# First attention's last turned rows ahead of the weights' sum, and the keys' squares on ScalarE

## The chip, the cores and the metric

One Trainium2 chip; the kernel runs as one program on 8 cores, each of which computes 128 rows of one sequence (4 sequences of 256 rows, two cores each) without talking to the others. The metric is the device time of the slowest core, in microseconds: 126.03 is the median of 3 runs (125.64 to 126.32). About 0.5%, or 0.63 us, is what a measurement of this kernel can tell from no change.

## The reference

Two gated layers on x (4 x 256 x 256), each with a cross attention and a feed-forward part, in float32:

```python
x = x + tanh(g_xattn[0]) * attention0(layernorm(x), ctx, ctx)      # 16 heads of 16, 4 key groups, rms-normed, rotary, causal
x = x + tanh(g_ffn[0])   * ffn0(layernorm(x))                      # ternary weights, rows quantised to 8 bits, gelu
x = x + tanh(g_xattn[1]) * attention1(layernorm(x), ctx)           # latent attention, 16 heads
x = x + tanh(g_ffn[1])   * ffn1(layernorm(x))                      # 64 experts of width 64, best 8, and a shared one

# attention0: k = rms_norm(ctx) * k_norm_w; q = rms_norm(q) * q_norm_w; softmax(q k^T / 4) v, then @ w_out.T
# ffn0: wq = clip(round(w / mean|w|), -1, 1) * mean|w|, for w1 (1024 x 256) and w2 (256 x 1024)
#       xq = round(x * 127 / max|x|) * max|x| / 127, by row
```

The change lies in attention0 and in the start of ffn0, which needs the mean of the absolute values of w1 and of w2 before it can round them.

## The kernel before, in words

Each engine has an order of work written out by hand; semaphores connect the orders, and an instruction that waits holds up all that stands behind it on its engine. `own(...)` also waits for the instruction itself.

**Start.** SyncE's queue loads x (L482), queries_in (L483), the mask, the first weights to be folded (`fold_raw`, L487), w1 and w2 (`w_raw`, L490, L491) and the rest; ScalarE's loads keys_in and the identity (L693, L694). VectorE takes the variance of x (L1340 to L1343; `a_var`), then the keys' sums of squares `ksq` (L1345, L1346), their variance (L1347, L1348; `k_var`), then the centred queries `xn` (L1351) and their rotation (L1356, L1359). ScalarE takes the roots of both variances (L698, L700), then tanh of the gates (L702). GpSimd multiplies and rotates the keys (L541 to L548) and scales them with the root (L552).

**First attention.** The 16 heads go in 4 sets of 4. For each set TensorE computes scores (L981), VectorE masks them and takes maxima (L1378), ScalarE takes exponentials (L725), TensorE turns them (L992), VectorE copies one half of the turned rows out of PSUM (L1385) and ScalarE the other (L732), and TensorE takes the rows' sums and the products with the values (L1008; `one_strips` are the sums, `v_strips` the values). Sets 0 and 1 share one bank of sums and values, sets 2 and 3 another. VectorE inverts the sums of a pair of sets (L1392), multiplies (L1396; `oT_sb`), TensorE does the output projection (L1053), VectorE the residual add (L1431; `x1_done`) and the centring `xn` (L1439).

**Weights' sums.** The absolute values of w1 and w2 are summed in three shares: GpSimd makes |w| of a part and folds it (L566 to L575; `w_folded`), VectorE reduces that fold (`sum_absolutes`, L1406), and ScalarE sums the rest (`absolutes`, L742). TensorE adds over partitions (`weight_sum`, L1032; n = 0 is w1, n = 1 is w2), VectorE makes mean and scale (`weight_scale`, L1411, L1413), GpSimd rounds (w1 L599, w2 L606), and ScalarE takes signs (L756), which gives the ternary weights of the feed-forward matmuls L1069 and L1093. The reduction of w1's part stands on VectorE in the loop over sets, before the first inverse and before the copy of set 3's turned rows; weight_sum(0) stands on TensorE before the sums of sets 2 and 3.

**Start of the feed-forward.** VectorE takes each row's maximum (L1444), step and scale (L1445, L1446) and rounds to `a_rnd` (L1447); TensorE turns it (L1061), VectorE copies it out as `aT` (L1450), and L1069 multiplies with w1q. The `folds` on TensorE (L889, L898) are products of weights of the second attention, used later; they stand between these steps, and ScalarE or VectorE copies them out.

Of the kernel before, what the change touches and what calls it, by code (L numbers as in the profile page):

```python
# [19 lines left out]
ALU = mybir.AluOpType  # L20
ACT = mybir.ActivationFunctionType
AX = mybir.AxisListType
# [10 lines left out]
KT = T // P  # L33
# [221 lines left out]
def flamingo_core(nc, x, keys_in, queries_in, consts, params, wout, w1, w2, fold_w, query_w, shared, experts, out):  # L255
# [7 lines left out]
    with ExitStack() as stack:  # L263
# [3 lines left out]
        def sem(name):  # L267
            return stack.enter_context(nc.semaphore(name))
# [20 lines left out]
        x_sb, kin, qin = sb("x_sb", [P, D]), sb("kin", [P, KINW]), sb("qin", [P, QINW])  # L289
        ctx_sb = kin[:, 0:KT * DC].rearrange("p (i d) -> p i d", d=DC)  # L290
# [5 lines left out]
        xn = sb("xn", [P, D])  # L296
# [8 lines left out]
        def param(name):  # L305
            for table, room in ((pars, par), (kins, kin), (qins, qin)):
                if name in table:
                    at, w = table[name]
                    return room[:, at:at + w]
# [49 lines left out]
        def spare_columns(n):  # L359

            return mout[:, n:n + 2].rearrange("p h c -> p (h c)")
# [68 lines left out]
        def across(a, n):  # L430
# [8 lines left out]
        e_in = [sem(f"e_in{q}") for q in range(QUADS)]  # L439
        dve_own, pool_own, act_own = sem("dve_own"), sem("pool_own"), sem("act_own")  # L440
        ones_ready, tg_ready = sem("ones_ready"), sem("tg_ready")
        k_var, k_root, a_var, a_root, strips_zero, v_ready = (
            sem(n) for n in ("k_var", "k_root", "a_var", "a_root", "strips_zero", "v_ready"))
        kr_ready, q_ready, kT_ready, keysT_sb, qT_ready, qT_sb_dve, qT_sb_act = (
            sem(n) for n in ("kr_ready", "q_ready", "kT_ready", "keysT_sb", "qT_ready", "qT_sb_dve", "qT_sb_act"))
        scores_ready, negmax_ready, exp_done, pT_ready, pT_sb_dve, pT_sb_act, sums_ready, pv_done = (
# [76 lines left out]
        def _(g):  # L523
# [49 lines left out]
            def fold_half(columns):  # L573
                w = columns.shape[-1] // 2
                return nc.gpsimd.tensor_tensor(columns[:, 0:w], columns[:, 0:w], columns[:, w:], ALU.add)  # L575

            def inverse_deviation(sum_ready, root_ready):

                g.wait_ge(sum_ready, 1)
                own(nc.gpsimd.tensor_scalar(var_eps[:], sq_sum[:], 1.0 / D, D * D * EPS, ALU.mult, ALU.add))  # L580
                last = nc.gpsimd.tensor_tensor(rstd[:], var_eps[:], minus_half[:], ALU.pow)
                last.then_inc(root_ready, 1)
# [9 lines left out]
            g.wait_ge(w2_in, 16)  # L592
            own(negative_part(spare_columns(6), w_raw[:, 1, 3 * q:4 * q]))
            half_absolutes(spare_columns(6), w_raw[:, 1, 3 * q:4 * q], spare_columns(2))
            fold_half(spare_columns(6)).then_inc(w_folded, 1)
            g.wait_ge(w_scale_ready, 1)
            for n in range(KD):
                cols = w_raw[:, 0, n * HID:(n + 1) * HID]
                nc.gpsimd.tensor_scalar(cols, cols, w_scale[:, 0:1], ROUND, ALU.mult, ALU.add).then_inc(w_rounded, 1)  # L599
            inverse_deviation(b_var, b_root)  # L600

            g.wait_ge(par_in, 16)
# [61 lines left out]
        def warm(func):  # L664

            n = len(warmed)
            warmed.append(func)
            nc.scalar.activation(table_warm[:, n:n + 1], ones[:, 0:1], func)  # L668
# [22 lines left out]
        def _(act):  # L691
# [2 lines left out]
            act.dma_start(c_sb[:, 0:P], consts[:, 0:P]).then_inc(ident_in, 16)  # L694
            act.wait_ge(ones_ready, 2)
            warm(ACT.Sqrt)
            act.wait_ge(a_var, 1)
            nc.scalar.activation(rk[:, 0:1], rkr[:, 0:1], ACT.Sqrt).then_inc(a_root, 1)  # L698
            act.wait_ge(k_var, 1)
# [185 lines left out]
        def _(pe):  # L885
# [56 lines left out]
            def folds(point):  # L942
                for n in range(folds_before(point), FOLDED[point]):
                    fold(n, point)
# [78 lines left out]
            def weight_sum(n):  # L1023
                pe.wait_ge(ones_ready, 3)
                pe.wait_ge(w_abs_act, n + 1)
                pe.wait_ge(w_abs_dve, n + 1)
                if n == 0:
                    pe.wait_ge(negmax_ready, QH)
                else:
                    pe.wait_ge(w_scale_ready, 1)  # L1030
                parts = slice(2 * n, 2 * n + 2)
                nc.tensor.matmul(bank[2][:, parts], mean_of[:], w_abs[:, parts], start=True, stop=True).then_inc(w_sum_ready, 1)  # L1032

            for s in range(SETS + 1):
# [8 lines left out]
                    sums_or_values(0, 1)  # L1043
                if s == 2:
                    values(1)
            weight_sum(0)
            for part in range(2):
                for s in range(2, SETS):
                    sums_or_values(s, part)
            pe.wait_ge(wout_in, 16)  # L1050
            for k in range(KD):
                pe.wait_ge(oT_sb, k + 1)
                last = nc.tensor.matmul(bank[1][:, 0:D], oT[:, k], wout_sb[:, k], start=(k == 0), stop=(k == KD - 1))  # L1053
            last.then_inc(wout_done, 1)
            weight_sum(1)
            folds("norm")


# [1 line left out]
            for k in range(KD):  # L1060
                last = nc.tensor.transpose(bank[6][:, k * P:(k + 1) * P], a_rnd[:, k * P:(k + 1) * P], ident)  # L1061
            last.then_inc(aT_ready, 1)
            folds("aT")
            pe.wait_ge(aT_sb, 1)
            pe.wait_ge(x1_done, 1)
# [270 lines left out]
        def _(dve):  # L1336
# [4 lines left out]
            own(nc.vector.bn_aggr(mv[:], stats[:]))  # L1341
            own(nc.vector.tensor_scalar(rkr[:, 0:1], mv[:, 1:2], 1.0 + EPS, EPS * EPS, ALU.mult, ALU.add))
            nc.vector.reciprocal(rkr[:, 0:1], rkr[:, 0:1]).then_inc(a_var, 1)  # L1343
            dve.wait_ge(kin_in, 16)
            own(nc.vector.tensor_tensor(ksq[:], ctx_sb, ctx_sb, ALU.mult))  # L1345
            own(nc.vector.tensor_reduce(rkr[:, 1:], ksq[:], AX.X, ALU.add))  # L1346
            own(nc.vector.tensor_scalar(rkr[:, 1:], rkr[:, 1:], 1.0 / DC, EPS, ALU.mult, ALU.add))  # L1347
            nc.vector.reciprocal(rkr[:, 1:], rkr[:, 1:]).then_inc(k_var, 1)  # L1348

            dve.wait_ge(qin_in, 16)  # L1350
            own(nc.vector.scalar_tensor_tensor(out=xn[:], in0=x_sb[:], scalar=mv[:, 0:1], in1=param("qw"),  # L1351
                                               op0=ALU.subtract, op1=ALU.mult))
            dve.wait_ge(a_root, 1)
            hw = HD // 2
            q3 = xn[:].rearrange("p (h d) -> p h d", d=HD)
# [31 lines left out]
            def invert_sums_of(c):  # L1387
                if c == 0:

                    dve.wait_ge(pv_done, 2)  # L1390
                dve.wait_ge(sums_ready, c + 1)
                own(nc.vector.reciprocal(psum_inv[:], sums_place(c)))  # L1392

# [10 lines left out]
            def sum_absolutes(n):  # L1404
                dve.wait_ge(w_folded, n + 1)
                nc.vector.tensor_reduce(w_abs[:, 2 * n + 1:2 * n + 2], spare_columns((4, 6)[n])[:, 0:D], AX.X, ALU.add  # L1406
                                        ).then_inc(w_abs_dve, 1)
# [8 lines left out]
            for s in range(SETS):  # L1416
                if s + 1 < SETS:
                    maxima(s + 1)
                if s == SETS - 1:
                    sum_absolutes(0)  # L1420
                    invert_sums_of(0)
                evacuate_pT(s)
                if s == 0:
                    copy_folds("scores")
            times_inverse(0)
            weight_scale(0)
            invert_sums_of(1)
            times_inverse(1)
            sum_absolutes(1)
            dve.wait_ge(wout_done, 1)  # L1430
            nc.vector.scalar_tensor_tensor(out=x_sb[:], in0=bank[1][:, 0:D], scalar=tg[:, 0:1], in1=x_sb[:],  # L1431
                                           op0=ALU.mult, op1=ALU.add, accum_out=x_sum[:]).then_inc(x1_done, 1)
# [5 lines left out]
            def centred(done):  # L1438
# [6 lines left out]
            own(nc.vector.tensor_scalar(step[:], maxc[:], 1.0 / 127.0, D * TINY * EPS ** 0.5 / 127.0, ALU.mult, ALU.max))  # L1445
            own(nc.vector.reciprocal(ascale[:], step[:]))  # L1446
            nc.vector.tensor_scalar(a_rnd[:], xn[:], ascale[:], ROUND, ALU.mult, ALU.add).then_inc(a_rnd_ready, 1)  # L1447
            weight_scale(1)
            dve.wait_ge(aT_ready, 1)
            nc.vector.tensor_scalar(aT[:].rearrange("p k t -> p (k t)"), bank[6][:, 0:D], -ROUND, None, ALU.add  # L1450
                                    ).then_inc(aT_sb, 1)
            dve.wait_ge(tg_ready, 1)
            dve.wait_ge(b_root, 1)
            own(nc.vector.tensor_scalar(adeq[:], step[:], rstd[:], w_mean[:, 0:1], ALU.mult, ALU.mult))
# [203 lines left out]
```

## Time and profile before

| | |
|---|---|
| median of 3 runs | 126.03 us (125.64 to 126.32) |
| the profiled execution, its own time | 125.58 us |
| its span on the slowest core (core 0) | 123.8 us |
| spans of the 8 cores | 122.7 to 123.8 us |
| granted TensorE clock | 0.999 to 1.000 of full |
| busy: TensorE, VectorE, ScalarE, GpSimd | 92%, 67%, 62%, 44% |

How to read the rows: times are us from the first instruction of the core. A row of the order in time gives start, duration, engine, line, operation, tile written <- tiles read, shape and count; in brackets the idle time of the engine ahead of it and what ended that. PE is TensorE's matmul, PEld its load of weights, DVE VectorE, ACT ScalarE, POOL GpSimd. Instructions of a kind that follow each other are merged into one row with their count, whose duration is then that of all.

### The profile page before, as it was taken

To read this page: it belongs to the slowest core of one execution; us is meant where nothing else is said; L and a number is where in the kernel's file an instruction comes from. 1 tells how busy PE (TensorE), PEld (TensorE's weight loads), DVE (VectorE), ACT (ScalarE), POOL (GpSimd) and SP (SyncE) were. 2 spreads that over 40 slices of the span, in tenths; PEclk is the share of its full clock that TensorE was granted. 3 is DMA by queue.
4 is the path that set the end of the run, shared out by engine and by line. 5 is a ranking of instruction groups with operands and counts; after the bars stand their busy time and mean duration, and the time that the engine had idled before them with its cause. 6 is when DMAs were issued, how large, how long until landed. Compare 5 with 4: busy or idle time off the path is not lost.

```text
span 123.8 us, 2602 instructions; the slowest of 8 cores (122.7 to 123.8 us)
## 1 busy us (share of the span) xinstructions
PE 113.8 (92%) x877; PEld 82.9 (67%) x879; DVE 83.3 (67%) x203; ACT 77.0 (62%) x190; POOL 54.5 (44%) x97
## 2 busy tenths in 40 slices
PE   5979897899799999999998999799999999999990
PEld 2436474664559787777765667576888888888880
DVE  0858985787872839689984742576498886888321
ACT  4347899596984263887754441493877767785420
POOL 5750798969502179699999980300000000000000
PEclk9999999999999999999999999999999999999999
DMA  4899999999999999999999999930000000000001
GB/s 109 154 312 294 313 349 303 297 343 326 316 325 336 319 331 336 299 330 345 316 347 329 316 312 304 300 131 4 3 0 0 0 0 0 5 0 0 0 0 42
DMA packets 6492, 25.21 MB, mean 204 GB/s; under 512 B 720, under 2 KB 1616, under 8 KB 6224
## 3 DMA queue, kind: packets, MB, share of 16 engines
q1 hardware_dynamic: 6192, 24.89, 63.1%
q10 hardware_dynamic: 288, 0.16, 0.5%
q8 instruction: 7, 0.11, 0.4%
q14 instruction: 5, 0.04, 0.1%
HBM read 24.92 MB, written 0.13 MB: 202 GB/s over the span
## 4 chain that ended last, share of the span: by engine, by line
PE 59%; POOL 18%; DMA 8%; DVE 7%; issue 2%; ACT 1%; SPq 1%; DVEq 0%
PE pair_bank L1279 18%; PE pair_bank L1304 11%; DMA w_raw<-w 8%; POOL own_low L427 6%; PE pair_bank L1130 4%; POOL own_cos L639 4%; POOL probs_all L645 4%; PE pair_bank L1293 3%; PE pair_bank L1233 2%; PE pair_bank L1224 2%; PE pair_bank L889 2%; PE pair_bank L1209 2%; PE pair_bank L898 2%; PE pair_bank L1147 2%; PE pair_bank L1197 2%
## 5 line engine op out<-in xcount | busy, mean ns | idle before, releaser
L1567 DVE TENSOR_TENSOR act_u<-silu,pair_bank 128x256 f32<-128x256 f32 x16 | 6.7, 421 | 9.0 <-ACT silu L857 8.2
L857 ACT ACTIVATE silu<-pair_bank,rstd 128x256 f32<-128x256 f32 (+1 forms) x17 | 7.8, 463 | 6.9 <-PE pair_bank L1279 6.8
L639 POOL TENSOR_TENSOR own_cos<-own_cos,partner_sin 128x384 f32<-128x384 f32 x8 | 8.0, 1003 | 6.9 <-DVE partner_sin L1509 6.9
L1130 PE MATMUL pair_bank<-hT,query_raw 128*128 128x128 f32 x64 | 8.7, 281 | 0.6 <-ACT hT L785 0.6
L867 ACT COPY actT<-pair_bank 128x256 f32<-128x256 f32 x16 | 6.0, 373 | 4.6 <-PE pair_bank L1293 3.6
L796 ACT ACTIVATE probs_all<-pair_bank,lneg 128x256 f32<-128x256 f32 x16 | 7.4, 469 | 2.1 <-DVE lneg L1513 1.7
L1130 PEld LDWEIGHTS pair_bank<-hT,query_raw 128*128 128x128 f32 x64 | 7.7, 191 | 1.4 <-issue 1.4
L427 POOL TENSOR_TENSOR own_low<-own_quads,w_high 128x256 fp32r<-128x256 f32 x12 | 8.5, 738 | 0.0
L725 ACT ACTIVATE probs_all<-masked,negmax 128x256 f32<-128x256 f32 x16 | 6.8, 496 | 2.4 <-DVE negmax L1378 2.4
L949 PE MATMUL pair_bank<-filler 128*128 128x512 bf16 x23 | 6.8, 449 | 1.4 <-POOL filler L525 1.3
L645 POOL TENSOR_SCALAR probs_all<-probs_all,linv 128x256 f32<-128x256 f32 x16 | 7.5, 488 | 0.1
L1525 DVE COPY probsT_all<-pair_bank 128x512 f32<-128x512 f32 x8 | 5.5, 688 | 3.0 <-PE pair_bank L1209 3.0
L1513 DVE TENSOR_REDUCE lneg<-pair_bank 128x2 f32<-128x512 f32 x8 | 5.5, 692 | 2.8 <-PE pair_bank L1197 2.7
L1570 DVE TENSOR_TENSOR act_w<-act_u,comb 128x256 f32<-128x256 f32 x16 | 6.8, 425 | 0.6
L804 ACT COPY q_heads<-pair_bank 128x256 f32<-128x256 f32 x8 | 3.0, 376 | 6.7 <-PE pair_bank L1130 6.6
L1378 DVE CUSTOM_DVE_ANT_0 masked<-pair_bank,c_sb 128x256 f32<-128x256 f32 x16 | 5.8, 421 | 1.9 <-PE pair_bank L981 1.9
L668 ACT ACT_TABLE_LOAD x4 | 5.1, 1283 | 1.7 <-PEq L1650 1.6
L1506 DVE TENSOR_TENSOR own_cos<-pair_bank,c_sb 128x384 f32<-128x384 f32 x8 | 4.5, 557 | 2.5 <-PE pair_bank L1154 2.1
L1293 PE MATMUL pair_bank<-c_sb,act_w 128*128 128x128 f32 x32 | 6.2, 274 | 0.0
L1304 PE MATMUL pair_bank<-fold_raw,actT 128*128 128x256 f32 x24 | 6.2, 379 | 0.0
L889 PEld LDWEIGHTS pair_bank<-fold_raw 128*128 128x128 f32 x32 | 4.2, 190 | 2.6 <-issue 1.9
L889 PE MATMUL pair_bank<-fold_raw 128*128 128x128 f32 x32 | 5.6, 297 | 0.2 <-DMA fold_raw<-fold_w 0.2
(248 smaller groups left out, 319.6 us busy)
## 6 DMA issues: line engine op xcount, KB each, us to landing
fold_raw<-experts SPq DMA_DIRECT2D x6, 768.0 KB, 24.4
fold_raw<-fold_w SPq DMA_DIRECT2D x8, 512.0 KB, 16.8
query_raw<-query_w SPq DMA_DIRECT2D x8, 448.0 KB, 19.5
own_quads<-experts SPq DMA_DIRECT2D x4, 768.0 KB, 20.8
query_raw<-experts SPq DMA_DIRECT2D x4, 768.0 KB, 26.7
w_raw<-w SPq DMA_DIRECT2D x2, 1024.0 KB, 11.7
w_raw<-experts SPq DMA_DIRECT2D x2, 768.0 KB, 22.9
par<-params SPq DMA_DIRECT2D x1, 640.0 KB, 16.7
```

The source lines that it names most:

```text
L427: return eng.tensor_tensor(quad_lo(q)[:, lo:hi], quad(q)[:, lo:hi], quad_hi(q).bitcast(F32)[:, lo:hi], ALU.subtract)
L639: nc.gpsimd.tensor_tensor(own_cos[p % 2][:], own_cos[p % 2][:], partner_sin[p % 2][:], ALU.add).then_inc(roped, 1)
L645: last = nc.gpsimd.tensor_scalar(probs[p % 4][:, j], probs[p % 4][:, j], linv[:, h:h + 1], 0.0, ALU.mult, ALU.add)
L725: nc.scalar.activation(set_probs[s % 2][:, g], masked[s % 2][:, g], ACT.Exp, bias=negmax[:, at:at + 1], scale=-1.0).then_inc(exp_done, 1)
L796: last = nc.scalar.activation(probs[p % 4][:, j], pair_bank[scores_pair(p)][:, j, 0:T], ACT.Exp, bias=lneg[:, h:h + 1], accum_out=lsum[:, ...
L857: nc.scalar.activation(silu[n % 2][:, 0:w], bank[n % 4][:, 0:w], ACT.Silu, scale=rstd[:]).then_inc(silu_done, 1)
L889: last = nc.tensor.matmul(dst[:, f * P:(f + 1) * P], lat(p, "wqr")[:, f * P:(f + 1) * P], lat(p, "wkr"), start=True, stop=True)
L949: nc.tensor.matmul(free_bank, filler[:, 0:P], filler[:], start=True, stop=True)
L1130: last = nc.tensor.matmul(bank[heads_bank(p)][:, j * P:(j + 1) * P], wq[:, dk, j], hT[:, dk], start=(dk == 0), stop=(dk == KD - 1))
L1279: last = nc.tensor.matmul(bank[n % 4][:, 0:w], h[:, k], src[:, k * w:(k + 1) * w], start=(i == 0), stop=(i == len(products) - 1))
L1293: last = nc.tensor.transpose(dst[:, c * P:(c + 1) * P], act_w[n % 2][:, c * P:(c + 1) * P], ident)
L1304: last = nc.tensor.matmul(acc, actT[n % 2][:, c], quad(n - 1)[:, at:at + D], start=False, stop=(n == QUADS and c == 1))
```

## The change

Five moves and one new piece of work:

- ScalarE takes the keys' squares with their sums, one instruction for each of the two key tiles, as soon as keys_in has landed; VectorE's multiply and reduction go. VectorE now centres the queries first and makes the keys' variance after that, behind a wait for the new semaphore `k_squared`.
- VectorE reduces w1's part (`sum_absolutes(0)`) behind set 3's copy and the first product, and scales (`weight_scale(0)`) behind the second product.
- TensorE adds w1's parts (`weight_sum(0)`) behind all sums and values, ahead of the output projection; w2's (`weight_sum(1)`) behind the turned activations, ahead of the fold that follows.
- VectorE reduces w2's part behind `a_rnd`, and scales w2 behind aT's copy.
- GpSimd folds w2's part behind the rounding of w1.
- The second inverse waits for the first product, as both use one tile.

```diff
@@ GpSimd
             half_absolutes(spare_columns(6), w_raw[:, 1, 3 * q:4 * q], spare_columns(2))
-            fold_half(spare_columns(6)).then_inc(w_folded, 1)
             g.wait_ge(w_scale_ready, 1)
             for n in range(KD):
                 cols = w_raw[:, 0, n * HID:(n + 1) * HID]
                 nc.gpsimd.tensor_scalar(cols, cols, w_scale[:, 0:1], ROUND, ALU.mult, ALU.add).then_inc(w_rounded, 1)
+            fold_half(spare_columns(6)).then_inc(w_folded, 1)
             inverse_deviation(b_var, b_root)
@@ ScalarE
             warm(ACT.Sqrt)
+            act.wait_ge(kin_in, 16)
+            for i in range(KT):
+                nc.scalar.activation(ksq[:, i], ctx_sb[:, i], ACT.Square, accum_out=rkr[:, 1 + i:2 + i]).then_inc(k_squared, 1)
             act.wait_ge(a_var, 1)
@@ TensorE
                 if s == 2:
                     values(1)
-            weight_sum(0)
             for part in range(2):
                 for s in range(2, SETS):
                     sums_or_values(s, part)
+            weight_sum(0)
             pe.wait_ge(wout_in, 16)
...
             last.then_inc(wout_done, 1)
-            weight_sum(1)
             folds("norm")
...
             last.then_inc(aT_ready, 1)
+            weight_sum(1)
             folds("aT")
@@ VectorE
             nc.vector.reciprocal(rkr[:, 0:1], rkr[:, 0:1]).then_inc(a_var, 1)
-            dve.wait_ge(kin_in, 16)
-            own(nc.vector.tensor_tensor(ksq[:], ctx_sb, ctx_sb, ALU.mult))
-            own(nc.vector.tensor_reduce(rkr[:, 1:], ksq[:], AX.X, ALU.add))
-            own(nc.vector.tensor_scalar(rkr[:, 1:], rkr[:, 1:], 1.0 / DC, EPS, ALU.mult, ALU.add))
-            nc.vector.reciprocal(rkr[:, 1:], rkr[:, 1:]).then_inc(k_var, 1)
-
             dve.wait_ge(qin_in, 16)
             own(nc.vector.scalar_tensor_tensor(out=xn[:], in0=x_sb[:], scalar=mv[:, 0:1], in1=param("qw"),
                                                op0=ALU.subtract, op1=ALU.mult))
+            dve.wait_ge(k_squared, KT)
+            own(nc.vector.tensor_scalar(rkr[:, 1:], rkr[:, 1:], 1.0 / DC, EPS, ALU.mult, ALU.add))
+            nc.vector.reciprocal(rkr[:, 1:], rkr[:, 1:]).then_inc(k_var, 1)
@@ invert_sums_of(c)
                 if c == 0:
                     dve.wait_ge(pv_done, 2)
+                else:
+                    dve.wait_ge(oT_sb, 1)
@@ VectorE, the loop over sets and behind it
                 if s == SETS - 1:
-                    sum_absolutes(0)
                     invert_sums_of(0)
                 evacuate_pT(s)
...
             times_inverse(0)
-            weight_scale(0)
+            sum_absolutes(0)
             invert_sums_of(1)
             times_inverse(1)
-            sum_absolutes(1)
+            weight_scale(0)
             dve.wait_ge(wout_done, 1)
...
             nc.vector.tensor_scalar(a_rnd[:], xn[:], ascale[:], ROUND, ALU.mult, ALU.add).then_inc(a_rnd_ready, 1)
-            weight_scale(1)
+            sum_absolutes(1)
             dve.wait_ge(aT_ready, 1)
             nc.vector.tensor_scalar(aT[:].rearrange("p k t -> p (k t)"), bank[6][:, 0:D], -ROUND, None, ALU.add
                                     ).then_inc(aT_sb, 1)
+            weight_scale(1)
```

## Rows read from the trace of the kernel before

**Rows 1.** View of all cores, span and mean granted clock: cores 0 and 4.

```profile
core 0: 123.8 us, clock 0.999
...
core 4: 123.5 us, clock 1.000
```

**Rows 2.** Chain of waits, core 0: start, duration, piece of work.

```profile
19.27 0.74 POOL mout L575
```

**Rows 3.** Order of time on core 0, 18.1 to 28.9 us, by engine.

```profile
18.17 0.62 PE L1008 MATMUL pair_bank<-probsT_all,v_strips 128*32 128x128 f32 x16
...
20.03 0.42 DVE L1406 TENSOR_REDUCE w_abs<-mout 128x1 f32<-128x256 f32 x1 [1.65 <-POOL mout L575]
...
20.36 0.95 DVE L1392 RECIPROCAL psum_inv<-pair_bank 128x128 f32<-128x128 f32 x1
...
20.71 0.35 PE L1032 MATMUL pair_bank<-w_abs,mean_of 128*128 128x2 f32 x2 [0.89 <-DVE w_abs L1406]
...
20.99 0.64 PE L1008 MATMUL pair_bank<-probsT_all,one_strips 128*32 128x128 f32 x16
...
21.35 0.69 DVE L1385 COPY probsT_all<-pair_bank 128x512 f32<-128x512 f32 x1
...
22.09 0.64 PE L1008 MATMUL pair_bank<-probsT_all,one_strips 128*32 128x128 f32 x16 [0.46 <-DVE probsT_all L1385]
...
22.15 0.21 DVE L1411 TENSOR_SCALAR w_mean<-pair_bank 128x1 f32<-128x1 f32 x1
...
22.40 0.16 DVE L1413 RECIPROCAL w_scale<-w_mean 128x1 f32<-128x1 f32 x1
...
22.55 1.06 PE L1008 MATMUL pair_bank<-probsT_all,v_strips 128*32 128x128 f32 x32
...
22.80 0.96 DVE L1392 RECIPROCAL psum_inv<-pair_bank 128x128 f32<-128x128 f32 x1 [0.24 <-PE pair_bank L1008]
...
23.54 1.30 PE L1053 MATMUL pair_bank<-wout_sb,oT 128*128 128x256 f32 x4
...
23.54 2.22 POOL L599 TENSOR_SCALAR w_raw<-w_raw,w_scale 128x1024 f32<-128x1024 f32 x2
...
24.88 0.48 DVE L1431 SCALAR_TENSOR_TENSOR x_sb<-pair_bank,tg,x_sb 128x256 f32<-128x256 f32 x1 [0.47 <-PE pair_bank L1053]
...
25.41 0.63 DVE L1439 SCALAR_TENSOR_TENSOR xn<-x_sb,x_sum 128x256 f32<-128x256 f32 x1
...
26.91 0.36 DVE L1447 TENSOR_SCALAR a_rnd<-xn,ascale 128x256 f32<-128x256 f32 x1
...
28.28 0.55 PEld L1069 LDWEIGHTS pair_bank<-ternary,aT 128*128 128x128 bf16 x4 [0.26 <-DVE aT L1450]
```

**Rows 4.** Order of time on core 4, 19.2 to 28.3 us, by engine.

```profile
19.24 0.62 PE L1008 MATMUL pair_bank<-probsT_all,v_strips 128*32 128x128 f32 x16
...
22.41 1.06 PE L1008 MATMUL pair_bank<-probsT_all,v_strips 128*32 128x128 f32 x32
...
22.91 2.21 POOL L599 TENSOR_SCALAR w_raw<-w_raw,w_scale 128x1024 f32<-128x1024 f32 x2
...
25.26 0.42 DVE L1439 SCALAR_TENSOR_TENSOR xn<-x_sb,x_sum 128x256 f32<-128x256 f32 x1
...
28.12 0.55 PEld L1069 LDWEIGHTS pair_bank<-ternary,aT 128*128 128x128 bf16 x4 [0.26 <-DVE aT L1450]
```

**Rows 5.** Order of time at the start: core 4, then two rows of core 0.

```profile
5.80 0.68 POOL L543 TENSOR_TENSOR kr<-kn,qin 128x128 f32<-128x128 f32 x1 [1.25 <-DMA qin<-queries_in]
...
4.14 0.27 DVE L1345 TENSOR_TENSOR ksq<-kin 128x128 f32<-128x128 f32 x1
...
9.35 0.71 PE L889 MATMUL pair_bank<-fold_raw 128*128 128x128 f32 x4 [0.23 <-DMA fold_raw<-fold_w]
```

**Rows 6.** Order of time, ScalarE on core 0: the square of 256 columns.

```profile
26.07 0.42 ACT L763 ACTIVATE squares<-xn 128x256 f32<-128x256 f32 x1 [0.16 <-DVE xn L1439]
```

**Rows 7.** The page, costliest groups: busy, mean ns | idle before, releaser.

```profile
L668 ACT ACT_TABLE_LOAD x4 | 5.1, 1283 | 1.7 <-PEq L1650 1.6
```

More of the change, by code:

```diff
@@ L441, in flamingo_core @@
         ones_ready, tg_ready = sem("ones_ready"), sem("tg_ready")
-        k_var, k_root, a_var, a_root, strips_zero, v_ready = (
-            sem(n) for n in ("k_var", "k_root", "a_var", "a_root", "strips_zero", "v_ready"))
+        k_squared, k_var, k_root, a_var, a_root, strips_zero, v_ready = (
+            sem(n) for n in ("k_squared", "k_var", "k_root", "a_var", "a_root", "strips_zero", "v_ready"))
         kr_ready, q_ready, kT_ready, keysT_sb, qT_ready, qT_sb_dve, qT_sb_act = (
```

## The prediction

> **What bounds the kernel now.** I read the view of all cores first: the spans lie close together, so whichever core is latest sets the time, and core 0 (123.8 us) and core 4 (123.5) serve as the two ends below [rows 1]. The chain of waits then says what orders the stretch that the change touches: on core 0 it runs over GpSimd's work on w1 and into the end of the first attention [rows 2]. The order in time on core 0 shows why [rows 3]. TensorE ends the values of set 1 at 18.79 (18.17 + 0.62), so the reciprocal of the first sums could start there, but VectorE stands 1.65 us in front of the w1 reduction (L1406), which GpSimd releases only at 20.0. The reciprocal starts at 20.36, the copy of set 3's turned rows at 21.35, set 3's sums at 22.09. Everything to the end hangs on that last time; I call it t. The loads of w1q for the first feed-forward matmul come at 28.28, t + 6.19.
>
> Core 4 is the other kind of core [rows 4]. Its queries_in landed late (GpSimd waited to 5.80 for it [rows 5]), so its values of set 1 end at 19.86, when w1's part was ready. Its t is 21.95 (22.41 less the 0.46 between set 3's sums and values on core 0 [rows 3]), and its w1q loads start at 28.12, t + 6.17. So each core has one of two limits: GpSimd's chain behind the landing of w1 (core 0), or the attention behind its inputs (core 4). The change can take only the first away.
>
> **Part one, the wait removed.** With the w1 reduction behind set 3's copy, the first reciprocal starts 0.07 after the values of set 1 end: 18.87 on core 0, 19.93 on core 4 (as now). From there 0.99 to the copy and 0.74 to set 3's sums [rows 3]: t = 20.60 on core 0 (1.49 earlier) and 21.66 on core 4 (0.29 earlier: there TensorE only loses its wait in weight_sum(0)). TensorE's turns of set 3 and ScalarE's half of the copy run beside the reciprocal; core 4 today has just this order of work and is held by weight_sum(0) alone, so I count no wait for them.
>
> **Part two, what now stands behind t.** All times are after t, from core 0 [rows 3].
> - Second reciprocal at 0.71 (22.80 - 22.09), its product behind its 0.96, at 1.7. The w1 reduction fits ahead of it: VectorE has a gap before 22.80 and gives back weight_scale(0). Cost 0.
> - Output projection now at 1.45. weight_sum(0), now ahead of it, adds one short pair of matmuls: at most its 0.35; today the sums behind it start 0.28 after it (20.71, 20.99), and I take that. The residual add comes 1.34 after the projection starts (24.88 - 23.54), so at 3.07, and xn (L1439) 0.53 later, at 3.60. Now they are at 2.79 and 3.32.
> - w1's scale: matmul over at 1.45 + 0.35, VectorE free after the product at about 1.9, two operations to 2.3 (22.15 to 22.56 today), so GpSimd rounds w1 from 2.4. Two passes of 1.11 (2.22 for two): the second runs from 3.5 to 4.6. Today rounding starts at 1.45 and ends at 3.67. **This is the cost**: the scale used to be ready before t was over, and is now last.
> - xn is issued at 3.60, into GpSimd's second pass. On core 0 today xn is issued 0.35 before GpSimd's pass ends and takes 0.63, ending 0.28 behind that pass; on core 4 it starts after the pass (22.91 + 2.21) and takes 0.42 [rows 3, 4]. So it waits for the pass. Nothing there shows how a wait of a whole pass goes: between no delay (xn over at 4.0) and the whole one (4.6 + 0.28 = 4.9). I take 4.9, by the pattern of the near row. The Trainium skill (SBUF — State Buffer, Who interferes with whom) says that a VectorE instruction with two SBUF inputs and a GpSimd instruction that reads SBUF exclude each other for the whole instruction, the later issued one blocking; by it xn would be over at 4.9, and without it at 4.0. The trace agrees on core 0, where 0.63 ends 0.28 behind the pass.
> - xn's end to a_rnd's end: 1.23 (26.04 to 27.27), so 6.13. Now 5.18.
> - sum_absolutes(1) now follows a_rnd: it starts about 0.3 after a_rnd's start, 6.05, and takes 0.42: 6.47. It also needs GpSimd's last fold, moved behind both passes: 4.6 + 0.74, or 5.6 with the wait for xn. If xn goes first instead (over at 4.0), the second pass, a_rnd and the fold follow each other: 5.05, 5.3, 6.0, and the reduction again ends at 6.45. Both orders meet here, which is why I trust this term.
> - weight_sum(1) now stands on TensorE between the turned activations and the fold ahead of the feed-forward. It starts 0.26 after the reduction (20.45 to 20.71), 6.73; the fold behind it 0.28 later at the most, about 6.95; such a fold takes 0.6 to 0.7 (0.71 at 9.35 [rows 5]) and the next loads overlap its end, so w1q's loads begin 0.45 later, between 0.2 and 0.7, at **7.4**. aT's copy is done by 7.1.
> - Beside it, at no cost: ScalarE's signs of w1 follow the two passes by the distance of today (each pass 0.95 later); the deviation on GpSimd, now behind its fold, is wanted by VectorE only behind aT; w2's rounding starts near 7.5 and has the feed-forward's first half, its Gelu and its maxima in front of its use. Of these the signs would show first; today L1069's loads wait for aT and not for them [rows 3], and the loads move by 1.2.
> - The folds behind the projection lose weight_sum(1) ahead of them, as much as weight_sum(0) adds; worth nothing, as a_rnd moves by 0.95 and they by none.
>
> So the stretch from t to w1q's loads grows from 6.18 to 7.4, by 1.2. Core 0: 20.60 + 7.4 = 28.0, 0.28 earlier. Core 4: 21.66 + 7.4 = 29.06, 0.94 **later**. Behind that point there is one serial chain on all cores (95.5 us left on core 0, 95.4 on core 4), so I add nothing there. The folds and query weights it uses are loaded by a queue that is ahead of it.
>
> **Part three, the keys' squares.** VectorE loses a multiply of 0.27 and a reduction and runs xn ahead of the keys' variance [rows 5]. On a core with early inputs the queries gain up to 0.5, but TensorE then waits for the first fold's weights (on core 0 it does already, at 9.35), so 0 remains. On a core like 4 the inputs are last: VectorE would now do two small operations between xn and the rotation, while the keys on GpSimd decide. I take 0, bounds -0.5 and +0.3. ScalarE has two squares of 64 columns ahead of its first root. The 256-column one takes 0.42 and 0.19 to read out [rows 6], so both are between 0 and 1.22. They start with keys_in, which lands ahead of queries_in, and even at 1.22 they end while VectorE is still at xn. Cost 0; if xn were done sooner, the rotation would wait for what is left of them. No table is loaded around the square in [rows 6], which ran under Gelu's table.
>
> **Sum.** Core 0: 123.8 - 0.28 = 123.5; core 4: 123.5 + 0.94 = 124.4, now the latest. The slowest core is 0.6 later. The profiled execution took 125.58 (span and 1.8 around it), below the median of 126.03; added to the median, 0.6 gives **126.6**. What a measurement tells from no change here is 0.5%, or 0.63 us, so the forecast lies at the upper edge of no change.
>
> **Rivals.**
> 1. The GpSimd pass does not hold xn up, and the fold and weight_sum(1) come in time. For: L1431 runs inside a pass today and takes only 0.48 [rows 3]. Against: it reads PSUM, xn does not. Then the stretch is 6.18 + 0.28: core 4 at 28.1, core 0 at 27.0, and the latest span is 123.5: 125.7. If the shorter start of the queries pulls the late cores too, by its 0.5, 125.2. Chance 0.25.
> 2. Slower by arrival: today the w1 wait hides 1.5 us of a late x or queries_in on core 0, and nothing would hide it any more. If in most executions one core is later than core 4 here by 0.6, it is 127.2. The point from which it decides is values of set 1 ending later than 19.86. For: those inputs landed at quite different times. Against: one profile shows only eight such times. Chance 0.14.
> 3. Square needs another table than the root on ScalarE: two loads of 1.28 [rows 7] ahead of a_root, the rotation about 1.5 later: 128. Against it [rows 6]. Chance 0.06.
> 4. The change does what it says and the terms of part two hold: 0.55, own range 126.1 to 127.1.
>
> **Numbers.** Faster by over 0.5% needs rival 1 with its second half, or most of it: 0.15. Slower by over 0.5%: rivals 2 and 3 and somewhat under half of the main case, 0.40. Within: 0.45. The range goes from 125.2 (rival 1's better end) to 127.3 (rival 2).
>
> **What would show it.** Right: the first reciprocal at about 18.9 on cores like 0; GpSimd's rounding starting about 2.4 after set 3's sums; xn taking well over 0.63 or the second pass stretched; weight_sum(1) ahead of its fold waiting for VectorE; w1q's loads 7.4 after t; the slowest core one whose attention was late. Wrong: xn at 0.42 with unstretched passes, w1q's loads nearer 6.4 after t, a third table load before the tanh, or set 1's values ending earlier on the late cores.

## The result, and the profile after

The change itself was run against the kernel before on one chip. The changed kernel took 126.19 us (median of 20 runs, 125.88 to 140.82) and the kernel before 125.84 (20 runs, 125.32 to 139.72): ratio **1.004 [1.0022, 1.0057]**. Times of 139 to 141 us are executions in which some cores were granted less clock; the ratio leaves them out. The changed kernel is slower by more than the measurement is uncertain, and inside the 0.5% that the prediction called no change. A second comparison, below, gave 1.0058 [1.0039, 1.0077], just outside it. The forecast was 126.6 (range 125.2 to 127.3); of the 0.4 us between it and 126.19, 0.19 is that the kernel before itself took 125.84 here and not the 126.03 to which the 0.6 was added. The profiled execution took 126.14 us; its cores:

```profile
core 0: 123.6 us, clock 1.000
core 1: 124.4 us, clock 1.000
...
core 4: 123.5 us, clock 1.000
...
core 6: 123.1 us, clock 1.000
```

The slowest is core 1, whose attention was late. Its first attention and what follows, in order of time (start, duration, engine, line, work, and in brackets the idle time ahead of it with what ended it):

```profile
19.40 0.62 PE L1011 MATMUL pair_bank<-probsT_all,v_strips 128*32 128x128 f32 x16
...
20.09 0.96 DVE L1396 RECIPROCAL psum_inv<-pair_bank 128x128 f32<-128x128 f32 x1 [0.48 <-PE pair_bank L1011]
20.14 1.06 ACT L745 ACTIVATE qk_room<-w_raw 128x1024 f32<-128x1024 f32 x1
...
21.08 0.69 DVE L1386 COPY probsT_all<-pair_bank 128x512 f32<-128x512 f32 x1
21.19 0.56 ACT L735 COPY probsT_all<-pair_bank 128x512 f32<-128x512 f32 x1
...
21.89 0.41 DVE L1410 TENSOR_REDUCE w_abs<-mout 128x1 f32<-128x256 f32 x1
21.90 0.65 PE L1011 MATMUL pair_bank<-probsT_all,one_strips 128*32 128x128 f32 x16 [0.29 <-DVE probsT_all L1386]
...
23.59 1.12 PE L1056 MATMUL pair_bank<-wout_sb,oT 128*128 128x256 f32 x4
...
24.46 2.37 POOL L598 TENSOR_SCALAR w_raw<-w_raw,w_scale 128x1024 f32<-128x1024 f32 x2 [2.32 <-DVE w_scale L1417]
...
24.75 0.49 DVE L1434 SCALAR_TENSOR_TENSOR x_sb<-pair_bank,tg,x_sb 128x256 f32<-128x256 f32 x1 [0.47 <-PE pair_bank L1056]
...
25.28 0.57 DVE L1442 SCALAR_TENSOR_TENSOR xn<-x_sb,x_sum 128x256 f32<-128x256 f32 x1
...
26.73 0.35 DVE L1450 TENSOR_SCALAR a_rnd<-xn,ascale 128x256 f32<-128x256 f32 x1
...
26.80 0.86 POOL L575 TENSOR_TENSOR mout<-mout 128x256 f32<-128x256 f32 x1
...
27.70 0.42 DVE L1410 TENSOR_REDUCE w_abs<-mout 128x1 f32<-128x256 f32 x1 [0.62 <-POOL mout L575]
...
28.03 0.41 DVE L1453 TENSOR_SCALAR aT<-pair_bank 128x256 bf16<-128x256 f32 x1
...
28.37 0.35 PE L1035 MATMUL pair_bank<-w_abs,mean_of 128*128 128x2 f32 x2 [0.80 <-DVE w_abs L1410]
...
29.00 0.64 PEld L1072 LDWEIGHTS pair_bank<-ternary,aT 128*128 128x128 bf16 x4
```

Read it against [rows 3]. The 1.65 us for which VectorE stood in front of w1's reduction is gone: the first reciprocal now waits only for TensorE, and set 3's sums start (t) at 21.90. The second half of the rows shows where the time went. GpSimd starts to round w1 at t + 2.56; its fold of w2, now behind both passes, starts at t + 4.90; VectorE waits 0.62 us for that fold (L1410), TensorE 0.80 us for VectorE (L1035, the mean of w2), and w1q's loads, queued behind it, come at 29.00, t + 7.10. Before they came at t + 6.19 [rows 3]. On all eight cores this stretch is 7.09 or 7.10, where before it was 6.15 to 6.19 on seven cores. (Where the sums of sets 2 and 3 follow each other without a gap, t is taken as the start of the values less 0.46, as in the prediction for core 4.) On core 7 it was 6.42 before: TensorE took 1.36 us for the values of sets 2 and 3 there instead of 1.06; why is not known. What comes behind the loads is 95.2 to 95.6 us in both kernels.

The start of core 1, where ScalarE now squares the keys:

```profile
4.34 0.26 ACT L699 ACTIVATE ksq<-kin 128x64 f32<-128x64 f32 x1 [1.21 <-DMA kin<-keys_in]
...
4.75 0.19 ACT L699 ACTIVATION_READ_ACCUMULATOR ksq<-kin 128x1 f32 x1
...
5.74 0.48 DVE L1348 SCALAR_TENSOR_TENSOR xn<-x_sb,mv,qin 128x256 f32<-128x256 f32 x1 [0.54 <-DMA qin<-queries_in]
```

Both squares take 0.60 us (4.34 to 4.94) and are over 0.8 us before queries_in lets VectorE begin xn (5.74). On core 1 ScalarE loads a table at 1.64 and the next at 7.02, behind both roots, so none stands around the squares; the page still has its four table loads on L668, as in [rows 7].

### The profile page after: what moved, and what is told of

Its sections match the earlier page's. It is cut to its first block, busy times and chain, and to the rows that moved or that the text cites. A ratio compares the mean times of both kernels' runs of the same rounds, so it can differ in the third digit from the quotient of the medians.

```text
span 124.4 us, 2608 instructions; the slowest of 8 cores (123.1 to 124.4 us)
## 1 busy us (share of the span) xinstructions
PE 115.2 (93%) x879; PEld 83.4 (67%) x879; DVE 83.1 (67%) x201; ACT 77.6 (62%) x194; POOL 55.1 (44%) x97
## 4 chain that ended last, share of the span: by engine, by line
PE 62%; POOL 18%; DVE 11%; DMA 4%; issue 2%; ACT 1%; SPq 0%; DVEq 0%; POOLq 0%
PE pair_bank L1282 18%; PE pair_bank L1307 11%; POOL own_low L427 6%; PE pair_bank L1133 4%; POOL own_cos L639 4%; DMA qin<-queries_in 4%; POOL probs_all L645 4%; PE pair_bank L1296 3%; PE pair_bank L984 2%; PE pair_bank L1236 2%; PE pair_bank L1227 2%; DVE masked L1379 2%; PE pair_bank L892 2%; PE pair_bank L1212 2%; POOL w_raw L598 2%
## 5 line engine op out<-in xcount | busy, mean ns | idle before, releaser
L952 PE MATMUL pair_bank<-filler 128*128 128x512 bf16 x24 | 8.2, 503 | 1.3 <-POOL filler L525 1.3
L952 PEld LDWEIGHTS pair_bank<-filler 128*128 128x128 bf16 x24 | 2.9, 123 | 5.5 <-issue 3.3
```

The lines of the kernel that those rows point to most:

```text
L952: nc.tensor.matmul(free_bank, filler[:, 0:P], filler[:], start=True, stop=True)
```

## The experiments

The experiments came in three groups, each on one chip with runs of the kernel before between them. Besides the ratio of the times I use a finer number: the mean span of all cores in all runs of a kernel, less that of the kernel before on the same chip. A span counts there only where that core's granted clock was at least 0.997. "Stretch" is from t to w1q's loads in the profiled execution. Of the kernel with one rounding pass nearly left out, below, there is only a profile, so it has no row here. The changed kernel stands first, from its run in the third group:

```
kernel                                stretch      mean span   ratio to the kernel before
changed (third group)                 7.09-7.11    +0.57       1.0058 [1.0039, 1.0077]
fold first                            6.31-6.34    -0.02       0.9995 [0.9978, 1.0012]
no squares on ScalarE                 7.09-7.10    +0.55       1.0032 [1.0016, 1.0049]
squares only                          6.15-6.17    +0.13       1.0028 [1.0006, 1.0050]
fold first, w2's sum early            6.11-6.12    -0.53       0.9958 [0.9943, 0.9974]
  the same, third group               6.11-6.12    -0.44       0.9972 [0.9957, 0.9986]
  without squares                     6.10-6.12    -0.40       0.9995 [0.9959, 1.0030]
  without squares, third group        6.11-6.12    -0.35       0.9976 [0.9963, 0.9988]
before, w1 later                      6.18-7.56    +0.73       1.0135 [1.0091, 1.0178]
changed, w1 later                     7.09-7.45    +0.55       1.0052 [1.0003, 1.0102]
```

The 95% uncertainty of a mean span's difference is 0.08 to 0.11 us, and 0.14 and 0.19 for the two with w1 later.

### Where the added stretch comes from

My theory after the result: GpSimd's fold of w2, moved behind the rounding, delays the chain fold, reduction, mean, and that chain ends the stretch. The first kernel of this group moves only the fold back:

```
             half_absolutes(spare_columns(6), w_raw[:, 1, 3 * q:4 * q], spare_columns(2))
+            fold_half(spare_columns(6)).then_inc(w_folded, 1)
             g.wait_ge(w_scale_ready, 1)
...
-            fold_half(spare_columns(6)).then_inc(w_folded, 1)
```

> The changed kernel with one move undone: GpSimd folds w2's part ahead of the rounding of w1 again, in the time in which it waits for w1's scale. Main theory (the stretch behind set 3's sums, t, is longer because the fold, the w2 reduction and weight_sum(1) follow the two rounding passes): the reduction no longer waits for GpSimd, weight_sum(1) comes at about t + 5.8 instead of t + 6.5, w1q's loads at t + 6.4 instead of t + 7.1 on every core, the slowest core 0.7 us earlier, about 0.998 of the kernel before. Rival A (the added matmuls of weight_sum(0) ahead of the projection and the folds on TensorE set the stretch): loads stay at t + 7.1, ratio 1.003 to 1.004. Rival B (xn and a_rnd held by the rounding passes set it): half of that, loads at t + 6.8, ratio 1.001.

The stretch fell to 6.31 to 6.34 (core 4 of it):

```profile
21.72 0.65 PE L1011 MATMUL pair_bank<-probsT_all,one_strips 128*32 128x128 f32 x16 [0.29 <-DVE probsT_all L1386]
...
22.81 0.73 POOL L575 TENSOR_TENSOR mout<-mout 128x256 f32<-128x256 f32 x1
...
25.12 0.47 DVE L1442 SCALAR_TENSOR_TENSOR xn<-x_sb,x_sum 128x256 f32<-128x256 f32 x1
...
26.46 0.35 DVE L1450 TENSOR_SCALAR a_rnd<-xn,ascale 128x256 f32<-128x256 f32 x1
...
26.73 0.41 DVE L1410 TENSOR_REDUCE w_abs<-mout 128x1 f32<-128x256 f32 x1
...
27.35 0.42 DVE L1453 TENSOR_SCALAR aT<-pair_bank 128x256 bf16<-128x256 f32 x1 [0.20 <-PE pair_bank L1063]
...
28.03 0.64 PEld L1072 LDWEIGHTS pair_bank<-ternary,aT 128*128 128x128 bf16 x4
```

The fold is over by 23.54, the reduction follows a_rnd at once, and 0.78 us of the 0.94 are back. The ratio, 0.9995, missed the 0.998 that I expected, though its interval (from 0.9978) just reaches it. In the profile a part is missing behind the stretch: there this kernel needs 95.5 to 95.7 us, 0.2 more than the others. VectorE's first rounding of the hidden values (L1473) took 0.69 us beside a GpSimd operation, where in the kernel of the next paragraph it took 0.49 and the second one was stretched. TensorE's turns of the hidden values wait for the first, and began 0.23 later.

The second one also puts w2's reduction directly behind w1's scale, in the time in which VectorE waits for the output projection:

```
             times_inverse(1)
             weight_scale(0)
+            sum_absolutes(1)
...
-            sum_absolutes(1)
             dve.wait_ge(aT_ready, 1)
```

> The changed kernel with GpSimd's fold of w2 ahead of the rounding and, beside that, VectorE's reduction of it directly behind weight_scale(0), in the gap in front of the residual add; weight_sum(1) stays behind the turned activations. Main theory: weight_sum(1) waits for nothing, its fold follows at t + 5.8, w1q's loads come with aT at t + 6.2; slowest core 0.9 us earlier than in the changed kernel, ratio 0.996 to the kernel before. Rival A (TensorE's own work sets the stretch): t + 7.1 and 1.003. If the reduction pushes the residual add back, t + 6.4 and 0.998.

The stretch is 6.11, below that of the kernel before, and the kernel is the **fastest of all**: 124.86 us against 125.41, and 124.90 against 125.18 in the third group. On core 5 the reduction now stands in a gap, and TensorE's mean of w2 waits for nothing:

```profile
21.85 0.64 PE L1011 MATMUL pair_bank<-probsT_all,one_strips 128*32 128x128 f32 x16 [0.29 <-DVE probsT_all L1386]
...
24.14 0.40 DVE L1410 TENSOR_REDUCE w_abs<-mout 128x1 f32<-128x256 f32 x1
24.33 2.38 POOL L599 TENSOR_SCALAR w_raw<-w_raw,w_scale 128x1024 f32<-128x1024 f32 x2 [1.93 <-DVE w_scale L1417]
...
27.28 0.29 PE L1035 MATMUL pair_bank<-w_abs,mean_of 128*128 128x2 f32 x2
27.48 0.42 DVE L1453 TENSOR_SCALAR aT<-pair_bank 128x256 bf16<-128x256 f32 x1 [0.53 <-PE pair_bank L1063]
...
27.96 0.16 PEld L1072 LDWEIGHTS pair_bank<-ternary,aT 128*128 128x128 bf16 x2
```

This also prices what the change gains. With the stretch as long as before (6.11 against 6.15 to 6.19, which is 0.06 of the gain) the mean span is 0.44 to 0.53 lower: by difference, the earlier t is worth about 0.4 us to a mean core. The changed kernel agrees: +0.94 of stretch less 0.4 is +0.54, and +0.57 was measured. The profiles of before and after alone would say more: t stands 2.58 us behind the values of set 1 before and 1.89 after, in the mean of the cores. But that execution of the kernel before has a mean span of 123.4, where its runs in the first and third group have 123.1 and 123.0: one profile is one draw of when w1 lands.

The changed kernel and this version were then run again on one chip:

> The changed kernel itself once more, beside the faster version and the kernel before on one chip. Ratio 1.004 (1.002 to 1.006), mean span of a core 0.55 to 0.65 us above the kernel before.

> The faster version (w2's fold ahead of the rounding, w2's reduction directly behind w1's scale) on the same chip. By the stretch from set 3's sums to w1q's loads (6.11 against 7.10) it should be 1.0 us faster than the changed kernel on the mean span of a core, ratio to the kernel before 0.996 (0.994 to 0.998).

As expected, they are 1.0 us apart (+0.57 and -0.44); both ratios lie higher than I wrote, 1.0058 and 0.9972, with 1.004 and 0.996 at the edge of their intervals.

### What holds xn

The prediction had xn held up by GpSimd's second rounding pass. In the rows of core 1, xn is issued at 25.28 and ends at 25.85; the two passes take 1.119 and 1.275 us, so the first ended at 25.58 (24.46 + 1.12). The view of that line on core 1 (shortest, median and longest duration in ns, first and last start):

```profile
L598 POOL TENSOR_SCALAR w_raw<-w_raw,w_scale x2: 1119/1197/1275, 24.5 to 25.6; 128x1024 f32<-128x1024 f32 x2
```

This kernel cuts the second pass to 8 columns:

```
-                cols = w_raw[:, 0, n * HID:(n + 1) * HID]
+                cols = w_raw[:, 0, n * HID:n * HID + (HID, 8)[n]]
```

> The changed kernel with GpSimd's second rounding pass cut to 8 columns: most of the second half of w1 is left unrounded, which is the part left out of the computation. Nothing of GpSimd then runs beside xn. Theory (xn and the second pass share the way to SBUF and xn slips in between the two passes): xn takes 0.42 instead of 0.57, is over 0.15 earlier, a_rnd follows 0.87 behind its end, the fold of w2 is over long before; w1q's loads come at t + 6.2 (in the version with the fold first: 6.32 with xn at 0.50). Rival (xn's 0.57 has nothing to do with GpSimd): xn stays at 0.57 and w1q's loads come at t + 6.4.

The rows of core 1, and the view of the line:

```profile
23.79 1.53 POOL L598 TENSOR_SCALAR w_raw<-w_raw,w_scale 128x1024 f32<-128x1024 f32 x2 [2.06 <-DVE w_scale L1417]
24.60 0.57 DVE L1442 SCALAR_TENSOR_TENSOR xn<-x_sb,x_sum 128x256 f32<-128x256 f32 x1
...
L598 POOL TENSOR_SCALAR w_raw<-w_raw,w_scale x2: 434/776/1119, 23.8 to 24.9; 128x1024 f32<-128x1024 f32 x1, 128x8 f32<-128x8 f32 x1
```

My theory **fell**: xn still takes 0.57. It is issued at 24.60, the first pass ends at 24.91 (its 1.12 again), and xn ends at 25.17, 0.26 behind it. So it is the first pass alone that holds xn, and the sentence that nothing of GpSimd runs beside xn was wrong. In the full kernel the second pass is 1.275 us long with xn beside it, where the passes of [rows 3] take 1.11: it is the second pass that then waits for xn, about 0.15 us. Here even its 8 columns take 0.434 us, from 24.91 to 0.17 behind the end of xn. The loads came at t + 6.38 or 6.39 (6.65 on core 2), by the rival's number; the rival's reason (xn's 0.57 has nothing to do with GpSimd) does not hold either, as the next group shows.

### Whether w1 is off the path

Both kernels with w1's and w2's loads issued behind the output projection's weights:

```
+            sp.dma_start(wout_sb[:], wout).then_inc(wout_in, 16)
             sp.dma_start(w_raw[:, 0], w1).then_inc(w1_in, 16)
             sp.dma_start(w_raw[:, 1], w2).then_inc(w2_in, 16)
-            sp.dma_start(wout_sb[:], wout).then_inc(wout_in, 16)
```

> The kernel before, with SyncE issuing the load of the output projection's weights (256 KB) ahead of w1 and w2 (1 MB each). At the 300 to 340 GB/s of the profile w1 lands about 0.8 us later. Main theory (the w1 reduction on VectorE is what holds the first reciprocal on most cores): set 3's sums start up to 0.8 later on the cores that waited, the mean span of a core grows by about 0.6 and the ratio to the kernel before is about 1.005 (1.003 to 1.007). Rival (the wait was cover over something else that ends as late, so the start of set 3's sums is set by the attention's inputs): mean span and ratio unchanged, 1.000.

> The changed kernel with the same exchange of loads, so w1 lands about 0.8 us later here too. Main theory (the change takes w1 off the path: GpSimd's fold of w1 ends 1 to 2.5 us ahead of its reduction on VectorE): set 3's sums stay 1.9 behind the values of set 1 on every core, and the ratio stays that of the changed kernel, 1.004 (1.002 to 1.006). Rival (w1 still decides through ScalarE's half of its absolutes, or through the rounding): w1q's loads come up to 0.8 later, the ratio is 1.008 or more.

In the kernel before with this exchange, GpSimd began w1 0.83 us later than in the profile of before (mean of the cores, 13.52 against 12.69), t came 0.74 later (22.52 against 21.78), and the mean span grew by 0.73: w1 is what holds it. The ratio, 1.0135, is far above the 1.005 that I expected; what the records show of that is told at the end. In the changed kernel t stayed 1.88 to 1.90 behind the values of set 1, and the mean span stayed at +0.55. In that execution w1 was later by 0.38 in the mean of the cores (13.12 against 12.74), so it is the weaker of the two tests. And one core of the eight shows a path as in the rival, core 4, where w1 was latest (GpSimd began at 13.84):

```profile
22.23 1.26 POOL L571 TENSOR_TENSOR mout<-mout 128x512 f32<-128x512 f32 x1
23.59 2.37 POOL L598 TENSOR_SCALAR w_raw<-w_raw,w_scale 128x1024 f32<-128x1024 f32 x2
24.05 0.93 DVE L1442 SCALAR_TENSOR_TENSOR xn<-x_sb,x_sum 128x256 f32<-128x256 f32 x1
```

GpSimd was still at w2's absolutes, so the rounding began without a wait, at t + 2.91. xn was issued 0.46 into the first pass, not 0.82 as on core 1, and took 0.93: it ended at 24.98, 0.27 behind the pass (23.59 + 1.12 = 24.71). The stretch there was 7.45. So on a core where w1 is late enough it still decides, but through GpSimd's queue.

### The keys' squares

> The changed kernel with the keys' squares back on VectorE. Main theory (this part costs and brings nothing, as late cores wait for inputs and early ones for the first fold's weights): values of set 1 end at 18.8 to 20.0 as now, ratio to the kernel before 1.003 to 1.004 as for the whole change. Rival (the squares on ScalarE bring the late cores 0.3 to 0.5 us and hide a part of the loss): ratio 1.006 to 1.008. Rival (they cost the late cores up to 0.3): 1.001 to 1.002.

> The kernel before with the keys' squares on ScalarE as the only change. Main theory: early cores are held by w1's part, late ones by their inputs: ratio 1.000, within 0.15%. Rival (the two small operations behind xn delay the rotation on cores whose queries_in is late): up to 1.002, only on cores where the reduction of w1 does not wait. No ScalarE table load ahead of tanh that the kernel before has not.

> The faster version (w2's fold ahead of the rounding, w2's reduction on VectorE directly behind w1's scale) with the keys' squares back on VectorE as before. If the squares on ScalarE cost or bring nothing, its ratio is that of the version with them, 0.996 (0.994 to 0.998). If they cost what the run of the squares alone hinted (0.15 us in the mean span of a core, ratio 1.003), it is 0.1 to 0.3 us faster than the version with them: 0.993 to 0.995. If they bring something (changed kernel without them: 1.003, with them 1.004 in another job, so hardly), 0.998.

> The faster version with the keys' squares on VectorE, on the same chip as the version with them on ScalarE. If the squares are worth nothing, the mean span of a core is within 0.1 us of it; 0.15 or more above it would make them a gain, 0.15 or more below a cost.

The first takes the squares out of the changed kernel, the third and fourth (one kernel, run in the second and in the third group) out of the fastest; the second brings them alone into the kernel before. The edit of the first:

```
-            act.wait_ge(kin_in, 16)
-            for i in range(KT):
-                nc.scalar.activation(ksq[:, i], ctx_sb[:, i], ACT.Square, accum_out=rkr[:, 1 + i:2 + i]).then_inc(k_squared, 1)
...
+            dve.wait_ge(kin_in, 16)
+            own(nc.vector.tensor_tensor(ksq[:], ctx_sb, ctx_sb, ALU.mult))
+            own(nc.vector.tensor_reduce(rkr[:, 1:], ksq[:], AX.X, ALU.add))
```

The first came as expected (1.0032, where I wrote 1.003 to 1.004). The squares alone were a miss: 1.0028 where I expected 1.000, mean span +0.13. But elsewhere that is not seen: +0.57 with them and +0.55 without in the changed kernel (different chips), -0.53 and -0.40 (different chips), -0.44 and -0.35 (one chip) in the fastest. The ratio of the third, 0.9995, lies above all that I expected, but its interval is wide (0.9959 to 1.0030), as cores were granted less clock in that group. So four pairs give the squares +0.13, +0.02, -0.14 and -0.09, each known to 0.1 or a little worse. The first is by itself just clear of zero and the others do not bear it out: no effect is shown either way, and if there is one it is about 0.15 us at most.

## Why the prediction came out as it did

The time came out, and so did the frame of the argument: 0.4% to 0.6% slower, the loss made between t and w1q's loads, w1's scale and rounding later than before, the latest core one with a late attention. One step on the way was wrong, and of the two orders that the prediction worked out for that stretch it took the one that did not happen.

- **The wait removed.** Right in kind; t came 1.88 instead of 1.81 behind the values of set 1. VectorE's copy of set 3 keeps its place (0.99 behind the reciprocal). ScalarE's own half of that copy stands behind its half of w1's absolutes (L745, 20.14 to 21.20); on a core like core 0 it used to be over 1.5 us ahead of t (20.53), and now both halves end together, 0.13 ahead of t. That may be the 0.07; no run tests it. The 1.49 us for a core like core 0 is only seen where the values of set 1 are as early as there; over all cores and runs the earlier t is worth about 0.4 us.
- **weight_sum(0) ahead of the projection.** Output projection at t + 1.69, predicted 1.45 with a term of at most 0.28 behind it: its size was right (0.24). But the 1.34 from the projection to the residual add held a wait inside the projection, which the later start swallows: it is 1.16 now (24.75 - 23.59). So the residual add came at t + 2.85, not 3.07, and xn at 3.38, not 3.60.
- **w1's rounding.** At t + 2.56 (predicted 2.4).
- **xn held by the second pass: the step that failed.** I put xn's end at t + 4.9, taking xn (3.60) to be issued inside the second pass (from 3.5). Both terms were off by 0.2 in opposite directions: xn is issued at 3.38, the first pass runs to 3.68. So xn takes 0.57, 0.15 more than alone (0.42 on core 4 in [rows 4]), ends at 3.95, and a_rnd ends at t + 5.18, exactly as before, not at 6.13. Whoever is waiting when a pass ends goes before the pass queued behind it, here at least. Of the signs named, xn "well over 0.63" did not show; the stretched second pass did. The prediction cited a rule of the Trainium skill (SBUF — State Buffer, Who interferes with whom), by which such a VectorE operation and a GpSimd one that reads SBUF, the memory on the chip, exclude each other. The traces agree with it: xn ended 0.26 to 0.27 behind the pass it met, whether it took 0.57 or 0.93 us. The prediction had it meet the wrong pass.
- **The fold and w2's reduction.** The prediction worked out a second order, with xn first (over at 4.0, reduction ended at 6.45), and trusted the term because both orders met. The second order is what happened, with the reduction ended at t + 6.22. That saved the sum, and the fold moved back alone (6.32) shows that this chain, and not xn, was the cost. The loads came at t + 7.10 instead of **7.4**, 0.3 too much. Of it 0.24 lies ahead of the end of the fold (5.76, predicted 6.0): the second pass ended at 4.93 instead of 5.05, and the fold ran beside a_rnd (0.86 us instead of 0.74) and not behind it. The rest lies behind the reduction: 0.88 to the loads, predicted 0.95. The residual add, 0.22 early, has no part in it: with xn issued at 3.60, still inside the first pass, xn would by the same rows have ended at 3.95 too.
- **The sum.** 0.3 too much in the stretch was offset by 0.07 too little in t, and by core 1's values of set 1 ending at 20.02, 0.16 later than the latest core in the profile of before (19.86). Predicted latest span 124.4, measured 124.4, partly by luck; the two comparisons of the medians gave +0.35 and +0.73 where 0.6 was predicted.
- **The squares.** No table load, 0.60 us hidden, cost within 0.15 of nothing.
- **Rivals.** The first was half right (the passes hold xn for 0.15 and not for 0.9) and fell by its other half: fold and mean do not come in time. For the second, arrival, the latest cores would have to move more than the mean. No experiment tested it by itself, but the runs speak against it: in the third group the slowest core moved by 0.65 us in the mean of the runs that the ratio counts, and all cores by 0.57. The third did not happen.

## What to carry to other kernels

A wait removed in front of one engine moves work behind it; list that work with its consumers and put each piece where its engine is waiting anyway. Here two moved pieces (GpSimd's fold of w2 behind the rounding, VectorE's reduction behind a_rnd) turned a gain of about 0.4 us into a loss of 0.57, and put back in earlier gaps they leave 0.44 to 0.53 of gain. And when a term is trusted because two orders give the same number, say which one the trace would show: the number can be near while the reason is not.

## What was not expected of the hardware

**Half the clock behind a long wait of TensorE.** The kernel before with w1 later has a stretch of 7.55 and 7.56 on cores 0 and 7, where it is 6.18 or 6.19 on the six others. Core 0, three pieces of time: from and to, length, busy time of TensorE with its instructions, of its weight loads, VectorE, ScalarE and GpSimd, then granted clock, DMA share and GB/s.

```profile
17.00:19.40 2.40, 2.40 (x57) 1.84 (x46) 1.98 (x9) 2.22 (x6) 2.23 (x3) 1.00 1.01 344
19.40:22.80 3.40, 1.94 (x26) 1.45 (x26) 1.94 (x4) 3.38 (x7) 3.07 (x5) 1.00 0.98 303
22.80:26.00 3.20, 3.10 (x49) 2.57 (x50) 1.67 (x6) 1.76 (x3) 3.12 (x4) 0.52 0.99 333
```

TensorE was busy for 1.94 us of the second piece; for 1.09 it waited for VectorE's sum of w1's part, for 0.47 for set 3's copy. Then it was granted about half its clock (0.52, so the level of 1.2 GHz and not that of 2.4): the matmuls of set 3 took 0.42 us each instead of 0.27, and VectorE waited 0.67 us for them ahead of the second reciprocal and 0.82 ahead of its product. On core 7 the first wait was 1.50 us and the clock behind it 0.55. Core 1 waited nearly as long as core 0 (1.04 and 0.47) and kept its clock, so these rows do not say where the limit is:

```profile
19.40:22.80 3.40, 2.01 (x30) 1.52 (x26) 1.91 (x4) 3.38 (x7) 3.07 (x5) 1.00 0.99 305
```

So 0.8 us of later data came with 1.37 or 1.38 us more on these two cores, on top of the 0.8; core 7 was the slowest of that execution (126.8 us). It is one reason why the ratio of that kernel was 1.0135. In that group cores of every kernel, the kernel before included, were also granted less clock (0.98 to 0.99 over the whole run on cores 4 to 7 of most executions), which is why the mean spans are the better measure there; how the rest of the ratio divides was not shown. Nor was it shown that the same drop makes the kernel before or the changed one slower now and then.

**A waiting operation goes ahead of a queued one.** xn, waiting during one GpSimd pass, ran before the next pass of the same queue (passes of 1.119 and 1.275 us above), on all eight cores of the changed kernel. Here a row of two passes did not shut VectorE out for the length of both.
